# Cross attention: which copy of keys each bank of queries waits for, and the order of the prologue

**Profiler page.** How to read it: one execution, slowest core, us unless ns; L and a number is a source line. 1 busy time by engine, 2 the same in 40 slices (tenths; PEclk the granted TensorE clock), 3 DMA queues, 4 the chain that set the end, 5 groups by cost and what they waited for, 6 DMA issues and landing times. The chain is left out here.

```text
span 2409.1 us, 63050 instructions
## 1 busy us (share of the span) xinstructions
PE 2205.0 (92%) x24521; PEld 1619.2 (67%) x24616; DVE 1427.1 (59%) x3269; ACT 1114.4 (46%) x2349; POOL 893.1 (37%) x1279
## 2 busy tenths in 40 slices
PE   8889999999999988889999999999999699669996
PEld 6678888888888875556666666666666577536664
DVE  2278787878787774645555555555555377652221
ACT  2233433333343432166666666666666178612221
POOL 2210101111110100036666666666665377633442
PEclk9899999999999998989999999999999799859998
DMA  6400000000000001300000000000000023322330
GB/s 233 128 3 0 0 0 0 0 0 0 0 0 0 0 1 62 100 1 0 0 0 0 0 0 0 0 0 0 0 0 1 1 70 104 102 87 96 104 105 23
DMA packets 48276, 73.67 MB, mean 31 GB/s; under 512 B 5985, under 2 KB 36790, under 8 KB 48232
## 3 DMA queue, kind: packets, MB, share of 16 engines
q1 hardware_dynamic: 45160, 64.99, 8.2%
q0 software_dynamic: 3072, 8.07, 1.0%
HBM read 52.40 MB, written 20.97 MB: 30 GB/s over the span
## 5 line engine op out<-in xcount | busy, mean ns | idle before, releaser
L1483 DVE TENSOR_TENSOR D_att<-D_ps_s,D_dexp 128x1024 f32<-128x1024 f32 x128 | 156.8, 1225 | 192.2 <-PE D_ps_s L1152 153.8
L370 PE MATMUL B_ps_m<-B_xT,B_wq 128*128 128x256 f32 x1024 | 233.4, 387 | 16.7 <-ACT B_kT L490 16.7
L1053 POOL TENSOR_SCALAR_AFFINE_SELECT D_att<-D_att 128x1024 f32<-128x1024 f32 x128 | 140.2, 1095 | 263.8 <-DVE D_att L1483 263.8
L412 PE MATMUL B_ps_m<-B_wo,B_oT 128*128 128x256 f32 x1024 | 234.4, 382 | 3.0 <-issue 1.8
L370 PEld LDWEIGHTS B_ps_m<-B_xT,B_wq 128*128 128x128 f32 x1024 | 194.7, 193 | 47.4 <-ACT B_kT L490 19.9
L333 POOL COPY B_ctx_v<-ctxT 128x77 f32 (+1 forms) x32 | 8.0, 251 | 572.3 <-PE B_ps_m L376 572.3
L412 PEld LDWEIGHTS B_ps_m<-B_wo,B_oT 128*128 128x128 f32 x1024 | 189.6, 190 | 30.1 <-issue 1.7
L569 DVE TENSOR_REDUCE B_mx<-B_ps_s 128x8 f32<-128x616 f32 x128 | 101.6, 794 | 156.5 <-PE B_ps_s L390 156.5
L1061 POOL TENSOR_TENSOR D_orms<-D_oms,D_half 128x32 f32<-128x32 f32 x32 | 174.0, 5437 | 2.7
L496 ACT ACTIVATE B_qT<-B_ps_m 128x512 f32<-128x512 f32 x128 | 76.5, 597 | 179.1 <-PE B_ps_m L370 179.1
L1152 PE MATMUL D_ps_s<-D_q2T,D_kT 32*128 32x256 f32 x1024 | 146.7, 402 | 0.0
(11 more groups left out here) (311 smaller groups left out, 4858.0 us busy)
## 6 DMA issues: line engine op xcount, KB each, us to landing
A_xT<-in_xT SPq DMA_DIRECT2D x16, 512.0 KB, 4.0
res<-in_x SPq DMA_DIRECT2D x16, 512.0 KB, 4.1
x_d<-res SPq DMA_DIRECT2D x8, 1024.0 KB, 4.6
wi<-in_L_ffn_wi SPq DMA_DIRECT2D x8, 1024.0 KB, 5.0
wo<-in_L_ffn_wo SPq DMA_DIRECT2D x8, 1024.0 KB, 7.4
out<-E_fin SPq DMA_DIRECT2D x7, 1024.0 KB, 7.1
C_wgu<-in_L_ffn_gate_up SPq DMA_DIRECT2D x8, 512.0 KB, 3.6
C_wdn<-in_L_ffn_down_proj SPq DMA_DIRECT2D x8, 256.0 KB, 2.7
```

What stands on the lines that cost most here:

```text
L370: last = nc.tensor.matmul(ps_m[:, bank, i * T:(i + 1) * T], wq[:, k, m * P:(m + 1) * P], xT[:, k], start=k == 0, stop=k == KD - 1)
L412: last = nc.tensor.matmul(ps_m[:, bank, 0:D], oT[:, q, r, t * P:(t + 1) * P], wo[:, r * Q + q], start=q + r == 0, stop=q + r == Q)
L1053: nc.gpsimd.affine_select(out=att[:, n % 2], in_=att[:, n % 2], compare_op=ALU.is_ge, fill=0.0, base=0, pattern=[[0, HT], [1, P]], channel ...
L1483: nc.vector.tensor_tensor(att[:, n % 2].rearrange("p h i -> p (h i)"), ps_s[:].rearrange("p a n -> p (a n)"), dexp[:, n % 2], ALU.mult).th ...
```

**Starting point.**

| what | value |
|---|---|
| time, median of 3 runs | 2407.81 us (2405.94 to 2411.2) |
| the profiled execution: its own time, its span | 2410.8 us, 2409.1 us |
| PE busy over the whole span | 2205.0 us (92%) |
| PE busy from 250 to 350 us, in the cross attention | 97.93 of 100 us, granted clock 1.00 |
| DVE, ACT, POOL busy from 250 to 350 us | 79.03, 39.74, 12.30 us |
| PE busy from 96 to 130 us, around the prologue | 22.18 of 34 us, granted clock 0.80 |

**Reference program.**

```python
# x: 32 batches of 256 x 256; ctx: 32 batches of 77 x 128, 16 heads of 64
x = layernorm(x + linear_attention(x))        # its layernorm is done in the stage below
qh = (x @ Wq).reshape(B, N, 16, 64).transpose(0, 2, 1, 3)
kh = (ctx @ Wk).reshape(B, M, 16, 64).transpose(0, 2, 1, 3)
vh = (ctx @ Wv).reshape(B, M, 16, 64).transpose(0, 2, 1, 3)
scores = jnp.einsum('bhnd,bhmd->bhnm', qh, kh) * 64 ** -0.5
attn = jax.nn.softmax(scores, axis=-1)
out = jnp.einsum('bhnm,bhmd->bhnd', attn, vh).transpose(0, 2, 1, 3).reshape(B, N, 1024)
x = layernorm(x + out @ Wo + bo)
...
```

**Patch.**

- Queries: the first bank of queries (number 3) waits for the first copy of keys and the second (number 2) for the second; before, it was the other way round.
- Prologue: GpSimd stages the keys of batch 0 and forms 1/std before it clears `prob`; VectorE waits for the cleared buffers only ahead of the first scores; TensorE projects the keys before it transposes the input, which goes to bank 1.
- Batch 0: ScalarE copies the transposed input and the keys of batch 1 before exponentials 1 to 3 of batch 0 instead of after them.

```diff
--- before.py
+++ after.py
@@ -339,11 +339,14 @@
                 stage_values(b, first)
 
             nc.gpsimd.memset(ctx_v[:], 0.0).then_inc(pads_ready, 1)
-            nc.gpsimd.memset(prob[:], 0.0).then_inc(pads_ready, 1)
             pool.wait_ge(w_loaded, 80)
             pool.wait_ge(ctx_loaded, 16)
+            stage_keys(0, first=True)
+            norm_scale(0)
+            nc.gpsimd.memset(prob[:], 0.0).then_inc(pads_ready, 1)
             pool.wait_ge(pads_ready, 2)
-            batch(0, first=True)
+            keep_residual(0)
+            stage_values(0, first=True)
             with pool.Fori(1, B) as b:
                 batch(b)
 
@@ -423,11 +426,12 @@
                     pe.wait_ge(res_ready, b * 2)
                 project_v(2, 1, 0, True)
 
-            def project_keys(b):
+            def project_keys(b, first=False):
 
                 pe.wait_ge(ctxk_ready, b + 1)
                 project_k(0, 3)
-                pe.wait_ge(xT_ready, b + 1)
+                if not first:
+                    pe.wait_ge(xT_ready, b + 1)
                 project_k(1, 2)
 
             def project_queries(b):
@@ -436,7 +440,7 @@
                     if n >= 2:
                         pe.wait_ge(q_ready, b * NQ + (n - 1))
                     else:
-                        pe.wait_ge(k_ready, b * NK + (2 - n))
+                        pe.wait_ge(k_ready, b * NK + (n + 1))
                     project_q(n, 3 - n % 2)
 
             def body(b, prev=True, more=True):
@@ -465,8 +469,8 @@
                 values(b)
 
             pe.wait_ge(w_loaded, 80)
-            transpose_x(0, 2)
-            project_keys(0)
+            project_keys(0, first=True)
+            transpose_x(0, 1)
             project_queries(0)
             pe.wait_ge(q_ready, NQ)
             scores(0)
@@ -518,21 +522,24 @@
                 nb = b + 1
                 if prev:
                     copy_oT(b - 1)
-                exponential(b, 1)
-                exponential(b, 2)
-                exponential(b, 3)
+                    for u in range(1, U):
+                        exponential(b, u)
                 if more:
                     copy_x(nb, 2)
                     copy_k(nb, 0, 3)
                     copy_k(nb, 1, 2)
+                if not prev:
+                    for u in range(1, U):
+                        exponential(b, u)
+                if more:
                     copy_q(nb)
                 copy_v(b, 0, 1)
                 if more:
                     exponential(nb, 0)
 
-            copy_x(0, 2)
             copy_k(0, 0, 3)
             copy_k(0, 1, 2)
+            copy_x(0, 1)
             copy_q(0)
             exponential(0, 0)
             body(0, prev=False)
@@ -611,10 +618,10 @@
                     shift(nb, 0)
                     shift(nb, 1)
 
-            dve.wait_ge(pads_ready, 2)
             norm_stats(0)
             norm_apply(0)
             norm_stats(1)
+            dve.wait_ge(pads_ready, 2)
             shift(0, 0)
             shift(0, 1)
             body(0, first=True)
```

**Predicted.** The prediction took TensorE to set the pace in the cross attention. From 2407.8 us it subtracted 21 us for the query waits and 5 us for the prologue, giving about 2382 us, range 2376 to 2392.

**Effect.** Change in run time: -1.2%.

The kernel after takes 2378.47 us (median of 4 runs, 2371.91 to 2382.6), beside 2406.88 us of the kernel before on the same chip (4 runs, 2402.99 to 2411.2). The ratio is 0.9879, with a 95% interval of 0.9851 to 0.9907: 28.4 us faster. The profiled execution took 2382.6 us, with a span of 2380.9 us.

The account below looks back on a forecast made before the run.

Parts of the forecast that it names:

- The pause costs more than its idle time: TensorE before the first bank of queries: 0.5 us idle, up to 0.78 us a batch lost, 0.70 counted for 30 batches: 21 us.
- the restart of the array: TensorE at the first queries after the pause: with the wait, it makes up the rest, up to 0.78 us a batch.
- Nothing behind the pause takes it back: Steady batches of the cross attention: VectorE and ScalarE have idle time in each, so the 21 us should stay won.
- The prologue, 5 us: Start of cross attention: 3.09 us of clearing and 3.54 us of key matmuls leave the chain; 5 of 6.6 us estimated.
- Batch 0, counted as nothing: New exponential order gives TensorE some 2.5 us, counted as nothing: VectorE works without pause, TensorE waits 0.7 us at the values.
- The fear of a lower clock: TensorE, never idle, granted less clock over 764 us of scores: 3% less costs 23 us, 5% gives about 2420 us.
- the forecast sum of 26 us: Whole change: the predicted savings of 21 us from the query waits and 5 us from the prologue, batch 0 counted as nothing.

**Why the prediction was right, and where it was not.**

The forecast was 2382 us, from 2376 to 2392; measured were 2378.47 us. The main cause of the gain is the wait of the first bank of queries, which stood for the second copy of keys where the first frees the bank: with the two waits exchanged alone on the kernel before, the time fell from 2404.08 to 2380.84 us, 23.2 of the 28.4 us that the whole change brings.

- **The pause costs more than its idle time: right, in mechanism and size.** The prediction read 0.78 us a batch as the upper bound from the spacing of ScalarE's copies, while the waits list showed 0.5 us, and counted 0.70 us for 30 batches, 21 us. The steady period fell from 24.476 to 23.736 us, 0.740 us a batch or 22.2 us. With the wait made 0.31 us longer (0.52 to 0.83 us) the period grew by 0.31 us, so the cost is the idle time plus a fixed 0.22 us. What the prediction called the restart of the array is mostly overlap: without the wait the first matmul of the queries starts 0.11 us behind the last one of the keys, with it 0.79 us, of which the profile shows 0.52 as idle time.
- **Nothing behind the pause takes it back: right.** With the second copy of keys made twice in the kernel after, its period stayed at 23.73 us, and from the end of the cross attention to the end of the span both kernels take 1493.4 us.
- **The prologue, 5 us: mis-sized.** The first scores came 3.8 us sooner (17.38 us after the first instruction of the cross attention, before 21.14), 3.5 with the new prologue alone. The step that failed was the statement that both the 3.09 us of GpSimd's clearing of `prob` and the 3.54 us of key matmuls leave the chain. The clearing left the statistics' way and came back beside the norm: GpSimd started it 0.07 us ahead of VectorE's two normalising instructions, which then took 3.05 us in place of 0.73. With the clearing moved behind the residual they took 0.73 us again and the first scores came 2.6 us sooner still (14.76).
- **Batch 0, counted as nothing: wrong, and from a misread row.** The prediction said that TensorE already waits 0.7 us for VectorE at the values of batch 0. That wait is real, but it stands at 901.72 us, in the last batch; the view of waits gives no times, and I put it where I expected it. In batch 0 of the kernel before, VectorE was done 2.4 us ahead of TensorE. The time from the first scores to those values fell by 2.2 us (22.54 to 20.35), down to what VectorE needs. TensorE had been that late before for a pause of 2.54 us, which the new order takes away, and also because the queries of batch 1 ran partly at the low clock (1.2 GHz) and took 8.83 us in place of 7.11. With them at 7.11 TensorE would have come to the values an estimated 0.7 us behind VectorE (2.4 less 1.7), and the prediction's "nothing" would have been nearly right. The new order of exponentials alone shortens the cross attention by 2.77 us, but the rest of the change without it is as fast as the whole (786.30 and 786.15 us of cross attention), since it comes to the same limit.
- **The fear of a lower clock: not borne out.** TensorE is busy 100.00 of 100 us now, and over the 715 us of steady batches the granted clock was 1.00.

By the traces: 3.8 us in the prologue, 2.2 us up to the values of batch 0 and 22.2 us in 30 batches are 28.2 us; the whole cross attention is 27.75 us shorter. That the forecast sum of 26 us came so close is in part luck: the prologue was put 1.2 us too high, the pause 1.2 us and batch 0 2.2 us too low. The 0.4 us between them lie behind the values of batch 0, which ran partly at the low clock in the kernel after (4.23 us in place of 2.85): from there to the values of batch 3 1.9 us were won and not 2.2. Open is what the order of the exponentials gives by itself from run to run: it hangs on where in the first 45 us of the cross attention the clock falls, and that was not the same in two traces of one kernel.

**What to carry to other kernels.**

When banks or buffers are used in turns, let each use wait for the copy that frees that very bank, in the order in which the copies come: two swapped waits cost 0.74 us in each of 30 batches here, more than the 0.5 us of idle time, and the spacing of the next engine's instructions shows the full price where the list of waits does not. Look up at what time a wait of the list stands before you lean on it. When a clearing on GpSimd is moved off one path, look at which VectorE instruction it then runs beside.

**What the runs showed of the hardware.**

A clearing on GpSimd (128x3072, 2.65 us) held up VectorE's `TENSOR_SCALAR` from SBUF to SBUF (128x256, two of them) until the clearing ended: 0.73 us became 3.05 beside one clearing and 5.48 beside two. The Trainium skill, "SBUF — State Buffer", section "SBUF: two separate sides", says that VectorE in a two-port mode and GpSimd share one pair of ports, which whoever starts first holds for its whole instruction; the traces agree, with 3.05 and 5.48 us. That this `TENSOR_SCALAR` runs in such a mode is shown by no run here.

The granted clock of TensorE fell to its lower level (1.2 GHz) in the first 45 us of the cross attention at places that differed between two traces of the same kernel: from about 140.4 to 143.8 us in one, where the values were running (4.23 us in place of 2.85), and near 124 to 127 us in the other, where the values then took 2.85 us (the two stretches in either trace, the granted clock behind the POOL column):

```profile
124.00:128.00 4.00, 4.00 (x29) 3.79 (x30) 3.86 (x7) 2.63 (x6) 1.17 (x2) 1.00 0.02 6
140.00:144.00 4.00, 4.00 (x123) 3.08 (x106) 2.67 (x5) 1.34 (x2) 1.11 (x2) 0.57 0.02 4
```

```profile
124.00:127.00 3.00, 3.00 (x43) 2.79 (x35) 2.93 (x5) 0.60 (x1) 1.41 (x2) 0.50 0.04 11
140.00:144.00 4.00, 4.00 (x222) 3.44 (x203) 3.81 (x7) 2.22 (x3) 0.66 (x1) 1.00 0.02 4
```

In the first of these two traces TensorE had stood idle for 2.86 us shortly before. It fell once more at the end of the cross attention, beside a pause of TensorE of 4.3 to 4.4 us: there the values of the last batch took 2.85 to 5.18 us in thirteen traces. Two traces of the kernel after differ by 1.8 us over the whole cross attention (786.15 and 784.38), and 1.1 of these lie in its last two batches, where these values took 4.89 and 3.58 us. So a prologue that is 2 or 3 us shorter need not make the cross attention shorter by as much, and one trace is not enough to judge it.
